# Two-expert layers with slots in two parts by token halves, and result gathers between row gathers in the last layer

**Profile.** One profiled execution on the slowest core, in us unless ns is written; L12 is line 12 of the kernel. 1 busy time (PEld: TensorE's weight loads), 2 busy tenths in 40 slices (PEclk: granted clock), 3 DMA queues, 4 the chain that ended last, 5 costly groups with the idle time before them and its releaser, 6 DMA issues.

```text
span 1036.8 us, 19750 instructions
## 1 busy us (share of the span) xinstructions
PE 633.6 (61%) x5961; PEld 524.4 (51%) x5968; DVE 725.4 (70%) x2251; ACT 515.2 (50%) x1099; POOL 540.2 (52%) x562
## 2 busy tenths in 40 slices
PE   7105962589841398364799981787772699994000
PEld 7004641278830276353699980354562489994000
DVE  6886676989988666588466664899988466663232
ACT  3611434767560033162688871778762278883000
POOL 0005757587100373761777877656112478862775
PEclk9999986699955599555799995899985599998555
DMA  9601331000020034121233341111000133351222
GB/s 292 174 23 41 103 67 54 20 4 2 1 80 2 21 93 90 48 79 38 64 93 91 87 66 50 46 34 43 20 30 30 28 81 88 92 86 47 84 71 73
DMA packets 82195, 65.76 MB, mean 63 GB/s; under 512 B 10651, under 2 KB 73755, under 8 KB 82099
## 3 DMA queue, kind: packets, MB, share of 16 engines
q1 hardware_dynamic: 68370, 36.49, 12.2%
q0 software_dynamic: 13728, 28.02, 11.8%
HBM read 38.52 MB, written 25.95 MB: 62 GB/s over the span
## 4 chain that ended last, share of the span: by engine, by line
PE 31%; DVE 18%; POOL 12%; issue 8%; ACT 3%; DMA 2%; POOLq 0%; ACTq 0%; DVEq 0%
POOL rt L1162 9%; PE bank L712 4%; PE bank L733 4%; PE bank L714 4%; PE bank L713 4%; PE bank L736 3%; PE bank L734 3%; POOL turned L1141 3%; DVE rt L896 2%; PE bank L696 2%; PE bank L473 1%; DVE arena L1891 1%; DVE arena L1884 1%; DVE kern L1943 1%; DMA turned<-xrows_moe,token 1%
## 5 line engine op out<-in xcount | busy, mean ns | idle before, releaser
L1141 POOL DMA_INDIRECT turned<-xrows_moe,token x234 | 257.6, 1101 | 280.6 <-DVE token L989 209.4
L1162 POOL DMA_INDIRECT rt<-y_moe,slot_i x192 | 187.0, 974 | 119.8 <-issue 54.6
L1020 DVE TENSOR_TENSOR turned<-turned 128x1024 bf16<-128x1024 f32 (+1 forms) x118 | 124.7, 1057 | 67.5 <-ACT turned L794 63.1
L790 ACT ACTIVATE turned<-bank,b1T 128x256 f32<-128x256 f32 x312 | 122.2, 474 | 48.5 <-PE bank L714 48.2
L733 PE MATMUL bank<-w2h,turned 128*128 x780 | 138.5, 220 | 0.7 <-DVE turned L1020 0.5
L734 PE MATMUL bank<-w2h,turned 128*128 x780 | 138.3, 220 | 0.0
L1060 DVE SCALAR_TENSOR_TENSOR x<-rt,small,x 128x128 f32<-128x128 f32 x192 | 64.9, 356 | 100.9 <-DMA rt<-y_moe,slot_i 99.6
L712 PE MATMUL bank<-rt,w1h 128*128 128x256 bf16 (+1 forms) x468 | 125.3, 268 | 9.4 <-issue 4.7
L713 PE MATMUL bank<-rt,w1h 128*128 128x256 bf16 (+1 forms) x468 | 124.3, 266 | 0.0
L714 PE MATMUL bank<-rt,w1l 128*128 128x256 bf16 (+1 forms) x468 | 124.1, 266 | 0.0
L736 PE MATMUL bank<-w2l,turned 128*128 x780 | 120.8, 220 | 0.0
(11 more groups left out here) (305 smaller groups left out, 1646.0 us busy)
## 6 DMA issues: line engine op xcount, KB each, us to landing
y_moe<-arena SPq DMA_DIRECT2D x118, 128.0 KB
xrows_moe<-xn SPq DMA_DIRECT2D x8, 512.0 KB, 3.2
turned<-xrows_moe,token POOLq DMA_INDIRECT x234
rt<-y_moe,slot_i POOLq DMA_INDIRECT x192, 2.5
x<-in_x SPq DMA_DIRECT2D x4, 512.0 KB, 5.9
arena<-in_w SPq DMA_DIRECT2D x1, 2048.0 KB, 9.7
xn<-in_w SPq DMA_DIRECT2D x8, 256.0 KB, 4.8
xrows_moe<-arena SPq DMA_DIRECT2D x4, 512.0 KB, 3.2
```

What stands on the lines that cost most here:

```text
L790: last = nc.scalar.activation(s["h32"][:, k % 2, o], bank[1 + 2 * (k % 2) + u // 2][:, W * (u % 2):W * (u % 2) + W], ACT.Gelu, bias=b1T[:, ...
L1020: nc.vector.tensor_tensor(s["hl16"][:, k % 4], s["h32"][:, r], s["hh"][:, k % 4], ALU.subtract)\
L1141: nc.gpsimd.indirect_dma_start(out=s["xs"][:, 2 * (t % BODY) + j], out_offset=None, in_=s["xdram"], in_offset=bass.IndirectOffsetOnAxis(ap ...
L1162: nc.gpsimd.indirect_dma_start(out=ytok[:, at % TOK], out_offset=None, in_=s["ydram"], in_offset=bass.IndirectOffsetOnAxis(ap=slot_i[:, k, ...
```

**Old kernel.**

| what | value |
|---|---|
| median of 3 runs | 1037.63 us (1036.14 to 1038.0) |
| the profiled execution | 1038.58 us, span 1036.8 us |
| busy share | VectorE 70%, TensorE 61%, GpSimd 52%, ScalarE 50% |
| chain that ended last | TensorE 31%, VectorE 18%, GpSimd 12% (L1162, the result gathers, 9% of the span) |
| row gathers, L1141 | 234, mean 1101 ns |
| result gathers, L1162 | 192, mean 974 ns |
| ScalarE's cast of a pair, L794 | 78, mean 1057 ns for 128x1024 |
| a ScalarE copy of 128x512, L782 | mean 597 ns |

**Computes.**

```python
x = x + 0.5 * _L0_ffn_ref(_layernorm(x), Wg, W1, W2)          # one expert a token
x = x + _L0_attn_ref(_layernorm(x), ...)
x = x + 0.5 * _L0_ffn_ref(_layernorm(x), Wg, W1, W2)
x = x + 0.5 * _L1_ffn_ref(_layernorm(x), Wr, W1, b1, W2, b2)  # two experts a token
x = x + _L1_attn_ref(_layernorm(x), ...)
x = x + 0.5 * _L1_ffn_ref(_layernorm(x), Wr, W1, b1, W2, b2)

def _L1_ffn_ref(x, Wr, W1, b1, W2, b2):                        # E = 8, D = 128, H = 512, K = 2
    probs = softmax(einsum('bsd,ed->bse', x, Wr))
    topv, topi = top_k(probs, 2)
    combine = sum(topv[..., None] * one_hot(topi, E), axis=2)
    for e in range(E):
        h = gelu(einsum('bsd,dh->bsh', x, W1[e]) + b1[e])
        acc = acc + combine[..., e, None] * (einsum('bsh,hd->bsd', h, W2[e]) + b2[e])
```

**Change tried.** In a two-expert layer the tokens are cut in two halves (the first and the second half of every sequence), each half gets 40 slot tiles of its own with experts padded to single tiles, and routing works in that order. The one-hot passes go half by half, each half has its own bank and its own token list, and the first half's row gathers may start when its list is there. As the two tiles of a pair can now belong to two experts, the up product and the Gelu go by tiles of 128, and the bias of down too. ScalarE casts only the first half of the Gelu's output, VectorE the other. In layer 6, row gathers run up to eight pairs ahead instead of four; from pair 26 on, two result gathers of the first half stand behind each pair's row gathers (28 in all, after a wait until the first 20 pairs are stored), and VectorE adds them in its loop. Of the 36 left, 4 stand ahead of the wait for the last stores and 32 behind it.

```diff
@@ program @@
-        ALIGN = {1: P, 2: W}
-        PAIRS = {k: -(-(k * T // ALIGN[k] + E - 1) * ALIGN[k] // W) for k in ALIGN}
+        HALVES = {1: 1, 2: 2}
+        UNITS = T // P + E
+        PAIRS = {k: HALVES[k] * UNITS // 2 for k in HALVES}
...
+        def place(k, t):
+            return t if k == 1 else t % STEPS // HSTEPS * PART + t // STEPS * HSTEPS + t % HSTEPS
...
+        def tiles_of(t):
+            return 1 if t % (UNITS // 2) == UNITS // 2 - 1 else 2
@@ moe_tensor @@
-                    last = nc.tensor.matmul(bank[7][:, 0:tiles], lo_hot[q % 2][:, :, t], hi_tok[q % 2][:, 0:tiles, t],
+                    last = nc.tensor.matmul(by_slot[q // 2], lo_hot[q % 2][:, :, t], hi_tok[q % 2][:, 0:UNITS, t],
...
-            PER = 3 - K
+            PER = 2
...
-                    for j, (at, width) in zip(js, ((0, P), (P, P))) if K == 1 else ((0, (0, W)),):
-                        o = bank[1 + 2 * r + u // 2][:, W * (u % 2) + at:W * (u % 2) + at + width]
+                    for j in js:
+                        o = bank[1 + 2 * r + u // 2][:, W * (u % 2) + P * j:W * (u % 2) + P * j + P]
@@ moe_scalar @@
-            def biased(t, k, e):
+            def biased(t, e):
                 waits(t)
                 for u in range(FC):
-                    o = slice(W * u, W * u + W)
-                    last = nc.scalar.activation(s["h32"][:, k % 2, o], bank[1 + 2 * (k % 2) + u // 2][:, W * (u % 2):W * (u % 2) + W],
-                                                ACT.Gelu, bias=b1T[:, ds(e + u, 1)])
+                    for j in range(tiles_of(t)):
+                        o, at = W * u + P * j, W * (u % 2) + P * j
+                        last = nc.scalar.activation(s["h32"][:, t % 2, o:o + P], bank[1 + 2 * (t % 2) + u // 2][:, at:at + P],
+                                                    ACT.Gelu, bias=b1T[:, ds(e[j] + u, 1)])
                 last.then_inc(s["gelu"], 1)
                 act.wait_ge(*s.at("gelu", t + 1))
-                nc.scalar.activation(s["hh"][:, k % 4], s["h32"][:, k % 2], ACT.Copy).then_inc(s["act"], 1)
+                nc.scalar.activation(s["hh"][:, t % 4, 0:2 * W], s["h32"][:, t % 2, 0:2 * W], ACT.Copy).then_inc(s["act"], 1)
@@ moe_vector @@
+            def tokens(h):
+                dve.wait_ge(*s.at("inv", 2 * h + 2))
+                nc.vector.tensor_scalar(token[:, UNITS * h:UNITS * (h + 1)], by_slot[h], T / 2, None, ALU.add).then_inc(s["idx"], 1)
             for q in range(2 * K):
...
-                done(nc.vector.tensor_tensor(hi_hot[:, 0:tiles], iota[:, 0:tiles], hi.to_broadcast([P, tiles, PART]),
+                done(nc.vector.tensor_tensor(hi_hot[:, 0:UNITS], iota[:, UNITS * h:UNITS * (h + 1)],
+                                             hi.to_broadcast([P, UNITS, PART]), ALU.is_equal))
...
+                if q == 2:
+                    tokens(0)
...
+            def cast(t):
+                if s["bias"]:
+                    dve.wait_ge(*s.at("act", t + 1 + RING))
+                    nc.vector.tensor_copy(s["hh"][:, t % 4, 2 * W:4 * W], s["h32"][:, t % 2, 2 * W:4 * W]).then_inc(s["cast"], 1)
...
             for t in range(pairs):
+                if t + 1 < pairs:
+                    cast(t + 1)
                 if t + 3 < pairs:
                     copy_turned(t + 3)
                 if t + 1 < pairs:
                     low(t + 1)
                 finish(t)
+                for i in s["amid"].get(t + 1, ()):
+                    combine_one(dve, s, i)
@@ moe_pool @@
-            pool.wait_ge(*s.at("idx", 1))
             for t in range(s["pairs"]):
-                if t >= AHEAD:
-                    pool.wait_ge(*s.at("turned", t - AHEAD + 1))
-                for j in range(tiles_of(s["K"], t)):
+                if t % (UNITS // 2) == 0:
+                    pool.wait_ge(*s.at("idx", 1 + t // (UNITS // 2)))
+                if t >= s["ahead"]:
+                    pool.wait_ge(*s.at("turned", t - s["ahead"] + 1))
+                for j in range(tiles_of(t)):
...
+                if t in s["amid"]:
+                    if t == min(s["amid"]):
+                        results_stored(pool, s, UNITS // 2)
+                    for n in s["amid"][t]:
+                        bring_one(pool, s, n)
...
+        def results_stored(pool, s, pairs):
             for r in range(YRING):
-                pool.wait_ge(ystored[r], YSTORED[r][s["index"] + 1])
+                pool.wait_ge(*stored_by(s, r, pairs))
+        def bring_one(pool, s, n):
+            K, ring, back = s["K"], s["ring"], s["back"]
+            t, k, nth = result(s, n)
+            if n >= back:
+                pool.wait_ge(*s.at("comb" if k == K - 1 else "half", result(s, n - back)[2] + 1))
+            at = place(K, t)
+            nc.gpsimd.indirect_dma_start(
+                out=ytok[:, n % ring], out_offset=None,
+                in_=s["ydram"][0:P * UNITS] if K == 2 and at < PART else s["ydram"],
+                in_offset=bass.IndirectOffsetOnAxis(ap=slot_i[:, k, at:at + 1], axis=0)).then_inc(brought[n % ring], 16)
         def moe_bring_all(pool, s):
...
+            left = list(range(sum(len(a) for a in s["amid"].values()), s["K"] * NT))
+            half = left if not s["amid"] else [n for n in left if n < s["K"] * NT // 2]
+            if s["amid"]:
+                for n in half:
+                    bring_one(pool, s, n)
+                left = left[len(half):]
+            results_stored(pool, s, s["pairs"])
+            for n in left:
+                bring_one(pool, s, n)
@@ layers @@
+        AMID = UNITS // 2 + 6
+        amid = {t: [2 * (t - AMID), 2 * (t - AMID) + 1] for t in range(AMID, UNITS)}
-        moe3 = moe("moe3", ln3, 2, **W1, order=by_steps)
-        moe6 = moe("moe6", None, 3, **W1, order=in_order, lg=lg_row)
+        moe3 = moe("moe3", ln3, 2, **W1, order=by_steps, back=2 * QUAD)
+        moe6 = moe("moe6", None, 3, **W1, order=by_half, lg=lg_row, ahead=BODY, ring=2 * QUAD, amid=amid)
```

More of the change, by code:

```diff
@@ L40 @@
 C_RESET = 520
-C_END = C_RESET + 256
+C_RESET2 = C_RESET + 256
+C_END = C_RESET2 + 256
 def program(nc, d, out):
@@ L183, in program @@
         token = sb("token", [P, NSLOT], I32)
[L184 to L190, removed]
+        per_e = sb("per_e", [P, 6, 2 * E])
+        assert UNITS % BODY == 0
+        starts = sb("starts", [1, 2, UNITS])
+        tcmp = {k: rt[0:1, 2:5, :].rearrange("p a b -> p (a b)")[:, 0:h * UNITS * E]
+                .rearrange("p (h t e) -> p h t e", h=h, e=E) for k, h in HALVES.items()}
+        tsum = {k: rt[0:1, 5, 0:2 * h * UNITS].rearrange("p (a h t) -> p a h t", a=2, h=h) for k, h in HALVES.items()}
+        pair_e = sb("pair_e", [1, 2 * UNITS // BODY], I32)
         block = ctx.enter_context(nc.Block())
@@ L472, in logits @@
                 for t in range(TPS * i, TPS * (i + 1)):
-                    last = nc.tensor.matmul(bank[6][:, E * t:E * t + E], xnT[:, P * t:P * t + P], router,
+                    at = E * place(K, t)
+                    last = nc.tensor.matmul(bank[6][:, at:at + E], xnT[:, P * t:P * t + P], router,
                                             start=True, stop=True)
@@ L568, in program, with gathered_by, stored_by @@
         brought = [sem(f"brought{k}") for k in range(TOK)]
-        GATHERED, YSTORED, BROUGHT = [[0] for k in range(BODY)], [[0] for r in range(YRING)], [0]
+        GATHERED, YSTORED, BROUGHT = ([[0] for i in range(n)] for n in (BODY, YRING, TOK))
         xdram, ydram = {}, {}
-        def tiles_of(k, t):
-            return 2 if ALIGN[k] == W else min(2, T // P + E - 1 - 2 * t)
-        for name, k in (("moe0", 1), ("moe2", 1), ("moe3", 2), ("moe6", 2)):
+        def tiles_of(t):
+            return 1 if t % (UNITS // 2) == UNITS // 2 - 1 else 2
+        def gathered_by(s, t):
+            return gathered[t % BODY], GATHERED[t % BODY][s["index"]] + \
+                sum(16 * tiles_of(u) for u in range(t % BODY, t + 1, BODY))
+        def stored_by(s, r, pairs):
+            return ystored[r], YSTORED[r][s["index"]] + 16 * len(range(r, pairs, YRING))
+        for name, k, ring in (("moe0", 1, TOK), ("moe2", 1, TOK), ("moe3", 2, TOK), ("moe6", 2, 2 * QUAD)):
             xdram[name] = nc.dram_tensor(f"xrows_{name}", [T, k * P], F32 if k == 1 else BF16, kind="Internal").ap()
@@ L580, in program @@
                 mine = [t for t in range(PAIRS[k]) if t % BODY == i]
-                GATHERED[i].append(GATHERED[i][-1] + sum(16 * tiles_of(k, t) for t in mine))
+                GATHERED[i].append(GATHERED[i][-1] + sum(16 * tiles_of(t) for t in mine))
             for i in range(YRING):
                 YSTORED[i].append(YSTORED[i][-1] + 16 * len(range(i, PAIRS[k], YRING)))
-            BROUGHT.append(BROUGHT[-1] + 16 * (k * NT // TOK))
+            for i in range(TOK):
+                BROUGHT[i].append(BROUGHT[i][-1] + 16 * len(range(i, k * NT, ring)) * (i < ring))
         xhl = arena[:, 0:4096].bitcast(BF16).rearrange("p (t c) -> p t c", c=2 * P)
@@ L593, in program, with moe @@
```

(137 more changed lines are left out.)

77 lines of the change are left out of this document (40 added, 37 removed).

**Predicted.** The prediction took TensorE to pace the two-expert loops and GpSimd's result gathers the last layer's end; -18 (routing) -18 (end) +12 (ScalarE) = -24 us gave 1013 us, range 997 to 1031.

**Outcome.** Slower: a run takes 9.3% more time than it did.

| | median | range |
|---|---|---|
| before | 1037.44 us | 1034.47 to 1040.88 |
| after | 1134.91 us | 1129.73 to 1136.33 |

The ratio is 1.0934 (95% interval 1.0912 to 1.0956): 97 us slower. The profiled execution after has a span of 1139.5 us, 102.7 us more than before's 1036.8; its time, 1141.31 us, lies somewhat above the range of the others.

A forecast was written before the change was run, and what follows sets the result against it.

The forecast's parts named there:

- shorter routing: Ahead of both two-expert loops: fewer comparison columns and earlier first-half row gathers save 9 us a layer, 18 us in all.
- the end of layer 6: Last layer: 32 result gathers leave the tail, 40 us, while its loop grows by about 22 us; net 18 us off.
- +12 us for ScalarE: Two-expert loops: narrow Gelus at 0.33 us make 3.2 us a pair, passing TensorE by 0.2 us; 12 us added.
- old pace of about 3 us: Two-expert loops: TensorE sets the pace at about 3 us a pair, 112 us for 39 pairs.
- TensorE's columns stay the same: Two-expert loops: the change leaves TensorE's matmul columns as they were; no time was added for it.
- way to the other side: Two-expert loops: narrow Gelu costs 0.39 us plus register work, 3.8 us a pair, about 1050 us; slower given 0.07.
- The tail: After the last layer's last store: 32 of the 64 result gathers leave, 40 us off.
- growth of layer 6's loop with the gathers between: 28 result gathers between row gathers make 5 us a pair, TensorE starves; the loop grows by about 22 us.
- GpSimd's wait for the first half's stores: Last layer: before its result gathers GpSimd waits until pair 19 is stored, some 17 us behind its own lead.

**Why the prediction was wrong.**

The forecast was 24 us faster, the sum of -18 us for shorter routing, -18 us for the end of layer 6 and +12 us for ScalarE, with TensorE's pairs at their old pace of about 3 us; the kernel became 97 us slower. The main cause is the time of TensorE's address instructions in the loops of the two two-expert layers. With the expert chosen tile by tile, TensorE's queue computes twice as many weight addresses a pair, and a pair takes 4.77 us instead of 2.99 (about 4.9 in the mean, as every fourth pair takes 5.4). Layer 3's loop grew by 72 us and layer 6's by 76 us. With nothing added to the old kernel but narrow matmuls and the second tile's own address instructions, it took 1177.95 us; with the narrow matmuls and shared addresses, 1040.69 us; with the whole change but fixed addresses on TensorE, 1024.34 us.

**The step that failed: "TensorE's columns stay the same".** The columns do stay the same, but the prediction took columns for TensorE's time and put nothing for the address instructions on its queue; register work stood only in its way to the other side, on ScalarE. At the full granted clock three 128-wide matmuls take 0.17 us. With an address instruction before the first and another before the third they take 0.22 to 0.25 us, as the starts of the first products of two groups of three show (timeline of TensorE after, layer 3, down products):

```profile
562.72 0.22 PE L755 MATMUL bank<-w2h,turned 128*128 x1
562.77 0.22 PE L756 MATMUL bank<-w2h,turned 128*128 x1
562.83 0.22 PE L757 MATMUL bank<-w2l,turned 128*128 x1
562.94 0.22 PE L755 MATMUL bank<-w2h,turned 128*128 x1
563.00 0.22 PE L756 MATMUL bank<-w2h,turned 128*128 x1
```

562.72 to 562.94 is 0.22 us for three. Before, in a two-expert layer, the same two instructions served three 256-wide matmuls (0.33 us) or six 128-wide ones (0.33 us) and were hidden. They became visible when the matmul work under each pair of them halved.

**The trace of before already showed it.** The one-expert layers chose the expert tile by tile even then, with the same 128-wide products. The chain of waits of the kernel before, in layer 2 (start, length that the chain gives to the line):

```profile
402.13 0.14 PE bank L712
...
402.32 0.06 PE bank L714
402.38 0.14 PE bank L712
402.51 0.06 PE bank L713
402.57 0.06 PE bank L714
402.63 0.21 PE bank L733
```

From one L712 to the next is 0.25 us, with 0.14 us on the first of three matmuls and 0.06 on the others. Over the 16 such groups of a pair, 0.22 to 0.25 us instead of 0.17 makes 0.8 to 1.3 us, some 60 to 100 us in the two layers (78 tiles each): the sign of the result could have been read from rows. The forecast took TensorE's pace from the two-expert loop alone, the stage that the change was about to turn into this form. The rest of the 1.78 us a pair is in places where the first matmul waits 0.2 us and more, as at each pair's start, and in the bias products; it was not taken apart.

The Trainium skill, "Perfetto Trace Analysis", section "Sequencer Loop", says that an engine's sequencer reads its instructions in turn, pushes those for the engine into a queue, and executes control instructions itself. The trace agrees: the address instructions stand in the records of TensorE's queue, 32 ns for an addition and 57 ns (median) for a fused one. Whether the queue's own time or the wait of the next matmul for its new address makes the gap, no run here tells apart. The same page, section "Identifying the Most-Contended Engine", judges TensorE by its matmul work against the peak and by the busy share of its weight loads, not by that of its matmuls; here the matmuls' share went from 100% to 97% while the loads' fell from 96% to 73%.

**ScalarE was sized too high.** The estimate was 0.33 us for a narrow Gelu with its bias pointer and 3.2 us a pair, above TensorE. The row of the kernel after gives 169.6 us for 624, that is 0.27 us, and 8 x 0.27 + 0.63 = 2.8 us:

```profile
L812 ACT ACTIVATE turned<-bank,b1T 128x128 f32<-128x128 f32 x624 | 169.6, 382 | 168.5 <-PE bank L737 124.9
```

With fixed addresses ScalarE never passed TensorE in layer 3, which issued 360 matmuls in 20 us. The 12 us put down for ScalarE were not there. By the Trainium skill, "ScalarE: Activation LUTs", section "What ACT_TABLE_LOAD costs", an activation with a bias pointer takes about 280 ns and 0.833 ns a column, and activations back to back overlap by about 93 ns; for this shape that gives an estimate of 0.29 us, and the trace is near it.

**What was right.** Routing became shorter by 7 us in each of the two layers (24.3 to 17.4 us in layer 6), forecast 9. The tail lost 41 us, forecast 40. The growth of layer 6's loop with the gathers between, forecast at 22 us, was 29 us with fixed addresses, where pairs take 3 us. In the changed kernel the gathers between lengthened the loop by only 7 us, since at 4.77 us a pair GpSimd's four gathers (5 us) hardly hold TensorE up. So without the address instructions the forecast of 1013 us would have been off by 11 us, inside its range.

**What came near by luck.** GpSimd's wait for the first half's stores was forecast at 17 us and was 22 us, but in the changed kernel with its slow pairs; the forecast was for pairs of 3 us. At that pace, with fixed addresses, the wait was 2.2 us:

```profile
891.10 0.95 POOL L1222 DMA_INDIRECT rt<-y_moe,slot_i  x1 [2.18 <-DMA y_moe<-arena]
```

GpSimd came to it hardly ahead: it issued the row gathers of pair 26 at 885.9 and 887.2 us, and TensorE transposed pair 24 at 889.8 us. From the layer's first row gather on, its gathers had followed each other with about 0.30 us between, and a pair's two took as long as TensorE's pair. The full lead of eight pairs was there in the changed kernel with its slow pairs, where the row gathers of pair 26 came at 972.4 and 973.7 us and the transposes of pair 19 at 976.5 us.

Layer 3's loop, with no gathers between, grew by 7 us with fixed addresses too (129.2 to 135.9 us); what caused this stays open. So if layer 6 shares that growth, the gathers there cost some 22 of the 29 us. The nearness of 1013 and 1024 us is therefore a balance of terms: the 12 us for ScalarE were not there, and some 14 us of growth that was not forecast, 7 in each loop, stood in their place.

**The sum of the two profiled executions:** -7 (routing of layer 3) + 72 (its loop) - 7 (routing of layer 6) + 76 (its loop) - 41 (tail) = 93 us. The other 10 us of the 102.7 lie in stages ahead of layer 3 (6 us) and between the two layers (4 us). The former differ between executions of the same code there: layer 3's last prefix matmul came at 476.0 us in the changed kernel and at 468.7 us in the changed kernel without gathers between.

**What to carry to other kernels.**

When a change splits work whose operands are addressed through registers, count the address instructions per unit of matmul time, not only the columns, and look for a stage of the same kernel that already has the new form: its pace is the price. If one address can serve two tiles, sharing it can be worth more than the padding that it costs; here the second tile's own addresses cost 137 us, and both kernels work through 78 tiles in a two-expert layer. A TensorE that reads nearly 100% busy can still be held up by address instructions on its queue: compare matmuls per 20 us and the weight loads' share before believing it.

**What the runs showed of the hardware that was not expected.**

- Narrow matmuls were as cheap by the column as wide ones when two tiles shared each address: 361 of them in 20 us, 55 ns each, with a new weight load for each (weight loads 19.99 us busy of 20), and in the kernel before a 256-wide one took 0.11 us. The Trainium skill, "TensorE: Matmul & The Clock Gate", section "Back-to-back issue gap", gives about 81 ns as the sustained figure at 128 columns; the measurement differs and decides here.
- The cost of the address instructions did not show at the lower clock level. At the start of layer 6's loop, where the granted clock was 0.50 (1.2 GHz), the products of a tile follow each other 0.107 us apart with no gap (TensorE's timeline after):

```profile
890.80 0.31 PE L735 MATMUL bank<-rt,w1h 128*128 128x128 bf16 x1
890.91 0.31 PE L736 MATMUL bank<-rt,w1h 128*128 128x128 bf16 x1
891.02 0.31 PE L737 MATMUL bank<-rt,w1l 128*128 128x128 bf16 x1
891.12 0.31 PE L735 MATMUL bank<-rt,w1h 128*128 128x128 bf16 x1
```

There three matmuls last 0.32 us, longer than the 0.22 to 0.25 us that the same three take with their address instructions at the full clock.
